# A graph network's gather loop: three TensorE updates posted by drains instead of by the last matmuls

### What is the reference?

```python
edge_index = jnp.stack([src, dst])
# layer 0: the gather loop of the kernel
xw = x @ W
ew = edge_attr @ edge_w
msg = xw[src] * ew
out = jax.ops.segment_sum(msg, dst, num_segments=x.shape[0]) + b
# layers 1 to 3 all aggregate with the same edges:
agg = jax.ops.segment_sum(x[src] * scale, dst, num_segments=N)
# layer 3 adds tanh, a sigmoid gate and a batch norm
```

### Which lines change?

The last matmul of each half of `a_products`, and of the window, no longer carries the semaphore update. A TensorE `drain` is issued behind the matmuls and carries it. The order of matmuls and all waits of the other engines stay as they are.

```diff
                 for g in (0, 1):
                     for i in range(GP):
                         at_pair = NPR * (j % HS) + 2 * GP * half + GP * g + i
-                        last = nc.tensor.matmul(PB[:, 4 + g, i * KW:i * KW + KW], hot_lo[:, at_pair, :], hot_key[:, at_pair, :], start=True, stop=True)
-                last.then_inc(s_amm, 1)
+                        nc.tensor.matmul(PB[:, 4 + g, i * KW:i * KW + KW], hot_lo[:, at_pair, :], hot_key[:, at_pair, :], start=True, stop=True)
+                nc.tensor.drain().then_inc(s_amm, 1)
...
                 for t in range(T8):
-                    last = nc.tensor.matmul(PB[:, 2 + n % 2, 0:WIN], msg[:, T8 * (n % 2) + t, :], hot_win[:, T8 * (n % 2) + t, :], start=(t == 0), stop=(t == T8 - 1))
-                last.then_inc(s_pe, 1)
+                    nc.tensor.matmul(PB[:, 2 + n % 2, 0:WIN], msg[:, T8 * (n % 2) + t, :], hot_win[:, T8 * (n % 2) + t, :], start=(t == 0), stop=(t == T8 - 1))
+                nc.tensor.drain().then_inc(s_pe, 1)
```

### What did one profiled run look like?

How to read it: one execution, slowest core, us unless ns; L and a number is a source line. 1 busy time by engine, 2 the same in 40 slices (tenths; PEclk the granted TensorE clock), 3 DMA queues, 4 the chain that set the end, 5 groups by cost and what they waited for, 6 DMA issues and landing times.

```text
span 3550.1 us, 35883 instructions
## 1 busy us (share of the span) xinstructions
PE 2309.8 (65%) x13014; PEld 1458.9 (41%) x13014; DVE 1599.4 (45%) x2521; ACT 498.1 (14%) x761; POOL 1617.4 (46%) x1695
## 2 busy tenths in 40 slices
PE   3355556556656566666666666576678699879970
PEld 2243344334434334444344434344444344545540
DVE  3255455454545455455445555545563411321136
ACT  0011111111111111111111111111110200201113
POOL 6666566556656565655555555555540200000000
PEclk6566666676766676666767667777778899989995
DMA  5122233323333333334343434343449677627641
GB/s 181 52 82 84 78 89 85 95 82 87 110 92 99 96 105 103 109 88 119 99 113 109 129 101 129 103 128 113 131 120 197 240 290 289 248 96 290 271 145 36
DMA packets 405652, 462.56 MB, mean 130 GB/s; under 512 B 160261, under 2 KB 298986, under 8 KB 405242
## 3 DMA queue, kind: packets, MB, share of 16 engines
q1 hardware_dynamic: 184686, 284.42, 22.9%
q0 software_dynamic: 54480, 112.65, 11.7%
q10 hardware_dynamic: 166332, 63.48, 7.3%
HBM read 372.09 MB, written 88.32 MB: 130 GB/s over the span
## 4 chain that ended last, share of the span: by engine, by line
another core or an unknown queue 38%; PE 36%; issue 9%; DVE 7%; ACT 6%; DMA 2%; ACTq 1%; DVEq 0%; SPq 0%
PE pb L1384 7%; PE pb L1385 7%; PE pb L1251 5%; ACT tmp L1450 5%; PE pb L1224 4%; PE pb L1214 3%; PE pb L1172 3%; PE pb L1283 2%; PE pb L1230 2%; DVE big L767 1%; DVE big L769 1%; PE pb L1359 1%; PE pb L1393 1%; DVE big L838 0%
## 5 line engine op out<-in xcount | busy, mean ns | idle before, releaser
L675 POOL DMA_INDIRECT big<-xw,big x1612 | 1523.5, 945 | 1034.8 <-issue 555.5
L838 DVE TENSOR_TENSOR big<-pb,big 128x512 f32<-128x512 f32 x404 | 259.5, 684 | 1161.8 <-remote 863.0
L1224 PE MATMUL pb<-big 128*128 128x98 f16 x3136 | 273.0, 248 | 751.2 <-ACT tmp L1450 616.0
L1251 PEld LDWEIGHTS pb<-big 128*128 128x128 f32 x3232 | 531.0, 251 | 369.4 <-issue 361.6
L1251 PE MATMUL pb<-big 128*128 128x64 f32 x3232 | 570.9, 339 | 147.4 <-issue 135.5
L1450 ACT CAST tmp<-pb 128x784 f16<-128x784 f32 x392 | 318.3, 812 | 2112.9 <-remote 1553.4
L1224 PEld LDWEIGHTS pb<-big 128*128 128x128 f16 x3136 | 231.4, 124 | 829.2 <-issue 435.4
L1384 PE MATMUL pb<-big,yT 128*128 128x512 f16 (+1 forms) x1274 | 460.5, 369 | 31.6 <-DVE yT L1047 28.0
L1385 PE MATMUL pb<-big,yT 128*128 128x512 f16 (+1 forms) x1274 | 460.5, 369 | 0.0
L767 DVE TENSOR_TENSOR big<-pb,big 128x2048 f16<-128x2048 f32 x196 | 447.2, 2282 | 0.8
L1172 PE MATMUL pb<-big 64*128 64x512 f32 x808 | 315.5, 867 | 112.2 <-DVE big L838 78.1
(11 more groups left out here) (191 smaller groups left out, 1419.5 us busy)
## 6 DMA issues: line engine op xcount, KB each, us to landing
big<-at SPq DMA_DIRECT2D x24, 6272.0 KB, 18.0
at<-tmp SPq DMA_DIRECT2D x196, 392.0 KB
big<-at ACTq DMA_DIRECT2D x32, 896.0 KB
big<-xw,big POOLq DMA_INDIRECT x1612
big<-in_ea SPq DMA_DIRECT2D x202, 64.0 KB
big<-at SPq DMA_DIRECT2D x13, 896.0 KB
big<-at ACTq DMA_DIRECT2D x24, 336.0 KB
tmp<-at ACTq DMA_DIRECT2D x8, 896.0 KB
```

What stands on the lines that cost most here:

```text
L675: nc.gpsimd.indirect_dma_start(gath[:, T8 * (n % NG) + t % T8, :], None, xw_d, bass.IndirectOffsetOnAxis(ap=src_i[:, t:t + 1], axis=0)).th ...
L838: nc.vector.tensor_tensor(msg[:, T8 * (n % 2) + 4 * q:T8 * (n % 2) + 4 * q + 4, :], PB[:, q, :].rearrange("p (t f) -> p t f", f=D), gath[: ...
L1224: last = nc.tensor.matmul(PB[:, 4 + g, i * KW:i * KW + KW], hot_lo[:, at_pair, :], hot_key[:, at_pair, :], start=True, stop=True)
L1251: last = nc.tensor.matmul(PB[:, 2 + n % 2, 0:WIN], msg[:, T8 * (n % 2) + t, :], hot_win[:, T8 * (n % 2) + t, :], start=(t == 0), stop=(t = ...
```

### How long did it take before?

| | before |
|---|---|
| time, median of 3 runs | 3563.97 us (3554.66 to 3573.59) |
| profiled execution | 3551.77 us, span 3550.1 us |
| TensorE busy (matmul / weight load) | 2309.8 us, 65% / 1458.9 us, 41% |
| VectorE / ScalarE / GpSimd busy | 45% / 14% / 46% |
| mean granted TensorE clock | 0.735 |
| chain that ended last | unknown releaser 38%, TensorE 36%, issue 9%, VectorE 7%, ScalarE 6% |

### What did the forecast say?

The prediction took the gather loop, about 2750 of 3550 us, as paced by transfers and casts as well as TensorE. Of 167 us for drains, 28 us should remain: 3564 + 28, about 3590 us, range 3400 to 3650 us.

### Did it help?

New time over old: 1.105, so slower.

The changed kernel takes 3940.55 us (median of 10 runs, 3924.96 to 3972.49) against 3565.26 us before on the same chip: ratio 1.105, 95% interval 1.1012 to 1.1088. It is 375 us slower, about 0.63 us for each of the 594 drains. The profiled execution has a span of 3915.6 us at a mean granted clock of 0.714.

What follows compares the result with a forecast made beforehand.

Steps and rivals of the forecast that it cites:

- A drain costs about the duration of one matmul, 0.25 or 0.34 us, 167 us of TensorE time in all.: Gather loop: each of 594 added drains takes one matmul's duration, 0.25 us behind products, 0.34 us behind windows; 167 us total.
- Most of it falls into waits that are there anyway; a sixth remains, 28 us.: Gather loop: most of the drains' 167 us hides in existing transfer and cast waits; a sixth, 28 us, lengthens the path.
- The last matmul's post may arrive late and a drain's would not, about 3395 us.: Gather loop's products: 1 us less post delay in each of 196 steps, less 28 us; about 3395 us; faster 0.33.
- The delay may lie in TensorE's true end, which a drain waits for as well.: Gather loop's products: the 4.3 us delay before a cast may be matmuls truly ending late, so drains would wait too.

Runs made afterwards that it cites:

- the run that has both: Against the kernel before: 594 drains added where the change put them, but the three updates carried by the last matmuls again; 3947.1 us, ratio 1.1075.

### Why was the prediction wrong?

I had forecast 3590 us, in a range of 3400 to 3650 us, with slower as the likeliest side at 0.40. Measured: 3940.55 us, 375 us over the kernel before. The direction of the likeliest case was right, the size wrong by more than ten times.

The main cause: a drain holds TensorE until the matmuls ahead of it have completed (in the run that has both, no drain ended before the update of its last matmul, in 551 recorded pairs), and in this loop many of their completions come late, by up to 16.4 us behind the A products, while GpSimd's indirect gathers run. Without the drain TensorE goes on with work that depends on none of it, as at 1521.76 us in the kernel before. With the drains kept and the updates given back to the last matmuls, so that the drains do nothing but hold, the kernel took 3947.1 us against 3567.5 us before. With the indirect gathers replaced by as many plain GpSimd transfers of the same size, the drains cost 46.6 us (2367.32 against 2320.69 us).

Step by step:

- "A drain costs about the duration of one matmul, 0.25 or 0.34 us, 167 us of TensorE time in all." This is the step that failed. I had taken the matmuls to be complete where the profile ends the last of them. Set against that end, the drains of the changed kernel ended 1157 us later in all, seven times the estimate. For completions on time the estimate was about right: with plain transfers in place of the gathers, a drain put off the next matmul's start by 0.24 to 0.28 us, some 150 us for 594 as an estimate, and the two pairs of kernels with plain transfers differed by 46.6 and 55.7 us in time, 0.08 to 0.09 us for each drain.
- "Most of it falls into waits that are there anyway; a sixth remains, 28 us." Part of it did, since 375 us is less than 1157 us, but about a third remained, not a sixth, and of the estimated 150 us with plain transfers also about a third. TensorE used to wait ahead of the A products, for ScalarE's cast. That wait did not matter much, as the edge products, the window's matmuls and the jobs of layer 1 had been done by then. The drains moved the standing still ahead of that work. In whole executions the idle time ahead of the A products (L1224), the window's matmuls (L1251), the edge products (L1172) and the `out_degrees` matmuls (L1230) went from 751.2 + 147.4 + 112.2 + 0.0 = 1010.8 us to 206.7 + 0.0 + 712.5 + 349.7 = 1268.9 us, 258 us more. TensorE's own busy time rose from 2309.8 to 2439.3 us, 130 us more. Part of this is that matmuls no longer overlap across a drain, which with plain GpSimd transfers made it rise by 57 us (1929.0 to 1985.9 us, clock 0.905 and 0.911); the rest I put down to the lower clock, 0.714 in the mean where it was 0.735, as my estimate, since no run changed the clock alone. Together that is 388 us, against a span that is 365.5 us longer (other groups' idle time makes up the difference).
- "The last matmul's post may arrive late and a drain's would not, about 3395 us." The first half was right: in the trace before, a cast started at 1526.22 us behind products that ended at 1521.92 us. The second half was wrong. The trace's own record of that semaphore has the update at 1526.20 us, 0.02 us ahead of the cast (the rows below this list), so neither ScalarE nor its queue was slow. Of the 392 updates behind the halves the trace before holds 376; 184 of these came over 1 us behind the modelled end, and all of them together 1336 us. With the drains the holds behind the same halves still add up to 919 us. In the run that has both, a drain ended at least 0.03 us after the update of the last matmul ahead of it, so it could not have posted sooner.
- "The delay may lie in TensorE's true end, which a drain waits for as well." This was right: in the changed kernel the drains ended up to 15.7 us behind the modelled end of the products and up to 36.3 us behind that of the windows. I gave it as a reason to doubt a gain, but did not price it. The rows at hand priced it: ScalarE had 171 waits of unknown release, 1553.4 us in all, 9 us each. If part of those was TensorE's late end, a drain behind each half had to hold TensorE for hundreds of microseconds.

The late update in the chain that ended last, kernel before (start, duration): the unknown wait ends with it, and the cast follows at 1526.22 us.

```profile
1519.47 6.73 another core or an unknown queue
1526.20 0.02 issue
```

The modelled end of a matmul and its semaphore update are apart, in the kernel before by 0.01 us at the least and by up to 16.4 us behind the A products; what happens in between the traces do not show. What waiting for it costs in time the runs give: 0.08 to 0.09 us for each drain where completions are on time, 0.63 us on average in this loop.

Taking away only the drain behind the windows, a third of all, left 3925.43 us: 358 of 380 us remained, and the other 392 drains ended 1155 us late in all instead of 919 us. The drains stand in a row on one engine and wait for overlapping delays, so a price per drain, of any size, would not have given the shares.

What stays open: why the indirect gathers delay TensorE's completions. The plain transfers differ from the gathers in three things at once: they name no index tile (`big<-xw` where the gathers have `big<-xw,big`), the rows are in order and not random, and GpSimd is busy 535 ns with each and not 944 ns. No run tells these apart. Nor do the runs say how much of the 1270 us that the kernel without drains gained by plain GpSimd transfers (3591.07 to 2320.69 us in the same session) is owed to the completions and how much to the gathers' own pace.

### What carries over to other kernels?

Let the last matmul carry the semaphore update (3565.26 us here, 3940.55 us with the drains), and put a drain into TensorE's queue only where nothing behind it could run. Before adding one, look for consumers of TensorE's results that start microseconds behind its modelled end, or show waits of unknown release: there the true completion may be late, and then a drain turns such a delay into a standstill of TensorE, while the delay itself stays. Here the updates behind the products came 1336 us late in all without drains, and the drains held TensorE for 919 us behind the same halves. The chain in time order tells a late completion from a slow consumer: here the unknown wait ended 0.02 us before the cast started, so the cast was waiting and not slow. If such waits are long, try what the loop costs with its indirect gathers replaced by plain transfers.

### What did the runs show of the hardware?

- With GpSimd's indirect gathers in flight, many of TensorE's completions are late: in the kernel before, 184 of 376 recorded updates behind the A products came over 1 us after the modelled end, and 104 of 160 behind the windows, 1336 and 733 us in all. With the same transfers in plain form it was none of 379 and none of 199. The matmuls' recorded starts show nothing of it: behind the products that ended at 1521.92 us, with their update at 1526.20 us, the next matmuls start at 1521.76 and 1522.42 us.
- The delay goes with the gathers in time as well. In the kernel before, the recorded updates of 263 halves of the products belong to halves that end within a series of gathers (pauses under 1.5 us between them): 173 of these are over 1 us late. Of the 113 that end outside such a series 11 are, and all 113 together come 26 us late.
- The updates of the other engines are not late: in the same trace the 319 recorded updates behind ScalarE's casts and the 283 behind VectorE's L838 came within 0.01 us of their instructions' ends.
- An unknown releaser does not mean that the profile lacks the event. The delayed updates are in the semaphore record of the trace (some records are missing, 16 of the 392 behind the products); the list of waits calls them unknown, as no instruction's modelled end is near them.
- A drain behind matmuls that complete on time ends 0.02 us behind the last one's modelled end (median, plain GpSimd transfers). It put off the next matmul's start by 0.24 to 0.28 us, and the kernel's time rose by 0.08 to 0.09 us for each.
- Where completions are late, the drain ends after them: with the updates on the matmuls and the drains behind, each of the 217 drains whose matmul's update was over 1 us late ended 0.03 to 1.41 us after that update, and in none of the five traces with drains does a weight load start between the modelled end of the last matmul and the drain's end.
- A plain 64 KB transfer occupies GpSimd for 535 ns, the indirect one for 944 ns.
